# Two layers of attention: the causal mask leaves TensorE, for a table of GpSimd in layer 0 and an addition of VectorE in layer 1

## The chip, the cores and the metric

The kernel runs on one core of a Trainium2 chip. Its engines work side by side, each through its own list of instructions in order: TensorE (PE, with its weight loads PEld), VectorE (DVE), ScalarE (ACT), GpSimd (POOL) and SyncE (SP), which issues transfers. The metric is the device time of one execution in microseconds (us).

## What is computed

Eight sequences of 512 tokens with 128 features pass through two layers, each an attention and a feed-forward part, each part with its input added and then normalized. Cut to what matters:

```python
# layer 0: 16 heads of 8 features, relative positions clipped at 16, causal
scores = einsum('bhid,bhjd->bhij', q, k) + einsum('bhid,ijd->bhij', q, rel_k[rel_idx])
scores = where(triu(ones((n, n)), k=1), -inf, scores)
attn = softmax(scores / sqrt(8));  ctx = attn @ v + attn @ rel_v[rel_idx];  x = layernorm(x + ctx @ W_o + b_o)
x = layernorm(x + ffn0(x))                    # token shift, sigmoid gate, squared relu
# layer 1: 8 heads of 128 features, one shared k and v, causal
scores = einsum('bhtd,bsd->bhts', q, k1) * scale
scores = where(tril(ones((T, T))), scores, finfo.min)
x = layernorm(x + (softmax(scores) @ v1) @ Wo.T)
x = layernorm(x + moe(x))                     # 8 experts, the two best per token
```

## The kernel before

**Tiles and units.** A sequence is one batch step b (NB = 8). Queries are taken in TT = 4 tiles t of P = 128 rows, and only the keys up to the tile count: n = 128(t+1) columns, the last 128 of them being the block on the diagonal, where the mask matters. A unit of layer 0 is one head and one query tile, 64 per batch (HEADS); two heads make a pair p, 32 per batch (PAIRS). A unit w of layer 1 is one head and one tile, 32 per batch (U1).

**A unit of layer 0.** TensorE's scores() multiplies qs and ks (L632: 48 rows, bfloat16 in parts that make up float32) into one of two PSUM banks of psa, and adds the mask by a second product of an identity with the table causal (L634); that one announces score_mm. GpSimd's spread() makes for each pair the table corr (L507) of relative-position terms in the last 144 columns (128 for t = 0), in two buffers, two pairs ahead. VectorE's unit_max() adds corr to the scores in PSUM (L1109) and takes the negated maximum (L1113). ScalarE's exp0() writes the exponentials into prob (L922). TensorE turns them by transposes (L646), ScalarE (L942) and VectorE (L1143) copy the turned ones to probT, GpSimd's window() cuts out the band near the diagonal into pwin (L518, L521), and TensorE multiplies by the values (L662) and the band (L671, L676).

**A unit of layer 1.** scores1() multiplies q and k (L736) into one of two banks of psb and adds the mask by a product (L737). VectorE's max1() takes the maximum (L1189), ScalarE the exponential with its sum (L970), VectorE its reciprocal (L1194), ScalarE scales (L977), TensorE turns (L749) and multiplies by the values (L758). The output projection is L839.

**What sets the order.** Each engine's list is merged from two lists of steps by run_turns() and a table of numbers per engine (TENSOR_ORDER, SCALAR_ORDER, POOL_ORDER, VECTOR_ORDER): "a5 b3" is five steps of list a, then three of list b. List a is layer 0 of batch b: score, turn, band and value steps, and behind them the steps post and ln of its feed-forward part. List b is first the preparation of batch b+1 (steps pre 0 to 5: projections L774 to L777, the splitting of q and k into bfloat16 parts at L1266 to L1269 and L568 to L571, and 128 small products L788 whose result is copied at L998 and L1272), and then layer 1 of batch b-1 with its gating. Batch 0 has no layer 1 beside it; the last layer 1 runs without a layer 0. After that come the experts. An engine that waits in its list holds all that stands behind it.

## Time and profile before

| | us |
|---|---|
| median of 3 runs | 1887.54 (1887.45 to 1887.9) |
| the profiled execution | 1889.0 |
| its span, first to last instruction | 1887.2 |
| TensorE busy, matmuls | 1579.9 (84%) |
| TensorE busy, weight loads | 1117.8 (59%) |
| VectorE busy | 1135.0 (60%) |
| ScalarE busy | 878.3 (47%) |
| GpSimd busy | 688.8 (37%) |
| mean granted clock of TensorE | 0.896 |

The durations in this document are from the profiled execution; 1.8 us of its time lie outside the span. A share over the whole span is an average of unlike stages: seven periods in which layer 0 of one batch runs with layer 1 of the one before, a first period of layer 0 alone, a last one of layer 1 alone, and then the experts. So stretches of the span are read, not the shares above. A matmul's row covers its way through the array, and the next one starts before it ends; what a product takes of the engine is read from the starts.

### The profile page before, as it was taken

What the parts mean: (1) busy time and instruction counts of PE and PEld (TensorE: products, weight loads), DVE (VectorE), ACT (ScalarE), POOL (GpSimd) and SP (SyncE); (2) the same over time, 40 slices, a digit from 0 to 9 for tenths busy, and PEclk for the clock granted to TensorE, in tenths of its full rate; (3) what the DMA queues carried; (4) which work ended last, traced back from release to release, by engine and by line L of the source; (5) the groups of instructions that cost most, each with busy time, mean ns of one, the idle gap of its engine ahead of it and who ended that gap; (6) DMA issues with size and microseconds to landing.
All of it is one profiled execution on the core that took longest, in us unless ns stands there. A gap on an engine that the chain in (4) does not pass through costs nothing. (4 is left out here: it accounts for less than half of the span.)

```text
span 1887.2 us, 40037 instructions
## 1 busy us (share of the span) xinstructions
PE 1579.9 (84%) x13868; PEld 1117.8 (59%) x13868; DVE 1135.0 (60%) x3165; ACT 878.3 (47%) x2103; POOL 688.8 (37%) x1035
## 2 busy tenths in 40 slices
PE   5986999699969996999699969996999685998540
PEld 3554667467746774677467746773677364776330
DVE  4766765776577657765776577656765642333453
ACT  2542574257425742574257425742573271665220
POOL 4543331533153315332533253324321202443664
PEclk7997999799979996999799969996999797999775
DMA  4930000000010001000000000000000000221211
GB/s 162 408 123 23 19 1 19 34 16 4 18 35 14 6 18 35 12 8 18 35 12 7 18 29 10 10 18 12 2 1 2 27 1 15 59 60 43 73 57 47
DMA packets 59924, 71.23 MB, mean 38 GB/s; under 512 B 9168, under 2 KB 50128, under 8 KB 59600
## 3 DMA queue, kind: packets, MB, share of 16 engines
q1 hardware_dynamic: 51408, 58.18, 9.0%
q0 software_dynamic: 4096, 8.40, 1.5%
q8 instruction: 116, 1.90, 0.4%
q10 hardware_dynamic: 4224, 2.10, 0.4%
q14 instruction: 80, 0.66, 0.1%
HBM read 31.15 MB, written 37.49 MB: 36 GB/s over the span
## 5 line engine op out<-in xcount | busy, mean ns | idle before, releaser
L518 POOL TENSOR_TENSOR pwin<-probT,second_sb 128x256 f32<-128x256 f32 x256 | 166.3, 650 | 740.9 <-DVE probT L1143 739.8
L922 ACT ACTIVATE prob<-psa,negmax 128x384 f32<-128x384 f32 (+3 forms) x512 | 266.8, 527 | 149.8 <-DVE negmax L1113 145.9
L1109 DVE TENSOR_TENSOR psa<-psa,corr 128x144 f32<-128x144 f32 (+1 forms) x512 | 159.1, 311 | 207.8 <-PE psa L634 203.2
L1113 DVE TENSOR_REDUCE negmax<-psa 128x1 f32<-128x384 f32 (+3 forms) x512 | 251.5, 491 | 17.5
L646 PE MATMUL psa<-first_sb,prob 128*128 128x128 f32 x1280 | 236.7, 284 | 8.1 <-DVE probT L1143 4.3
L507 POOL TENSOR_TENSOR corr<-cN,second_sb 128x288 f32<-128x288 f32 (+1 forms) x256 | 197.4, 772 | 19.8 <-DVE psa L1109 12.0
L942 ACT ACTIVATE probT<-psa 128x128 f32<-128x128 f32 (+3 forms) x256 | 111.9, 437 | 190.9 <-PE psa L646 184.7
L662 PE MATMUL psa<-probT,vp 128*32 128x128 f32 x2560 | 192.8, 281 | 1.2 <-ACT ctx_all L929 0.9
L632 PE MATMUL psa<-ks,qs 48*128 48x384 bf16 (+3 forms) x512 | 162.2, 317 | 37.3 <-ACT prob L922 31.0
L758 PE MATMUL psb<-p1T,v 128*128 128x128 f32 x1280 | 187.6, 277 | 0.1
L736 PE MATMUL psb<-k,q 128*128 128x128 f32 (+3 forms) x512 | 185.7, 446 | 1.2 <-DVE q L1280 0.9
L646 PEld LDWEIGHTS psa<-first_sb,prob 128*128 128x128 f32 x1280 | 148.1, 145 | 50.9 <-issue 39.6
L977 ACT ACTIVATE p<-p,ri 128x128 f32<-128x128 f32 (+3 forms) x256 | 142.9, 559 | 66.3 <-DVE ri L1194 64.7
L758 PEld LDWEIGHTS psb<-p1T,v 128*128 128x128 f32 x1280 | 164.3, 193 | 3.0 <-issue 2.5
L1189 DVE TENSOR_REDUCE nm<-psb 128x1 f32<-128x128 f32 (+3 forms) x256 | 123.2, 481 | 55.6 <-PE psb L737 54.2
L970 ACT ACTIVATE p<-psb,nm 128x128 f32<-128x128 f32 (+3 forms) x256 | 133.5, 522 | 38.9 <-DVE nm L1189 34.1
L1143 DVE COPY probT<-psa 128x128 f32<-128x128 f32 (+3 forms) x256 | 123.9, 484 | 41.6 <-PE psa L646 39.9
L662 PEld LDWEIGHTS psa<-probT,vp 128*32 128x32 f32 x2560 | 121.9, 110 | 44.7 <-issue 39.8
L749 PE MATMUL psb<-first_sb,p 128*128 128x128 f32 x640 | 117.8, 282 | 10.0 <-ACT p1T L1024 5.9
L634 PE MATMUL psa<-causal,ident_b 128*128 128x128 bf16 x512 | 120.4, 235 | 0.0
L632 PEld LDWEIGHTS psa<-ks,qs 48*128 48x128 bf16 x512 | 47.8, 93 | 117.8 <-issue 56.9
L593 POOL TENSOR_TENSOR probT<-prob,qs 128x352 f32<-128x352 f32 x78 | 72.2, 929 | 105.0 <-ACT qs L1047 97.1
(212 smaller groups left out, 2706.7 us busy)
## 6 DMA issues: line engine op xcount, KB each, us to landing
sent<-x SPq DMA_DIRECT2D x37, 512.0 KB, 13.5
qk_parts<-p SPq DMA_DIRECT2D x16, 384.0 KB, 2.9
qs<-qk_parts SPq DMA_DIRECT2D x192, 32.0 KB
ks<-qk_parts SPq DMA_DIRECT2D x192, 32.0 KB
ks<-sent SPq DMA_DIRECT2D x78, 64.0 KB, 1.7
sent<-ks SPq DMA_DIRECT2D x78, 64.0 KB, 1.6
we_sb<-in_we SPq DMA_DIRECT2D x1, 4352.0 KB, 16.0
x_sb<-in_x SPq DMA_DIRECT2D x8, 256.0 KB, 2.7
```

Source lines behind the costliest of these rows:

```text
L507: pool.tensor_tensor(corr[:, p % 2, :, w0:WG, :], cN[:, b % 2, t, h:h + 2, :].unsqueeze(2).broadcast_to([P, 2, WG - w0, R]), near[:, w0:WG ...
L518: ins = pool.tensor_tensor(pwin[:, p % 2, :, 0:P], probT[:, p % 2, :, t, :], nearT[:, 0:P].unsqueeze(1).broadcast_to([P, 2, P]), ALU.mult)
L632: pe.matmul(scores_at(u)[:, 0:n], qs[s:s + KS, h // 2, P * t:P * t + P], ks[s:s + KS, h // 2, 0:n], start=True, stop=False)
L646: ins = pe.transpose(psa[:, TB, P * j:P * j + P], prob[:, u // 2 % 2, u % 2, P * j:P * j + P], ident[:])
L662: ins = pe.matmul(psa[s:s + STRIP, XB, P * t:P * t + P], vp[:, j, h + par, :], probT[:, p % 2, par, j, :], start=(j == 0), stop=False)
L736: pe.matmul(scores1_at(b, w)[:, 0:n], q1[:, h, P * t:P * t + P], k1[:, 0:n], start=True, stop=False)
L758: ins = pe.matmul(psb[:, XB, P * t:P * t + P], v1[:, j, :], p1T[:, w % 2, j, :], start=(j == 0), stop=(j == t))
L922: act.activation(prob[:, u // 2 % 2, u % 2, 0:n], scores_at(u)[:, 0:n], ACT.Exp, bias=negmax[:, u // 2, u % 2:u % 2 + 1]).then_inc(exp_don ...
L970: act.activation(p1[:, w % 3, 0:n], scores1_at(b, w)[:, 0:n], ACT.Exp, bias=nm1[:, w:w + 1], accum_out=rs1[:, w:w + 1]).then_inc(e1_done, 1)
L977: act.activation(p1[:, w % 3, 0:n], p1[:, w % 3, 0:n], ACT.Copy, scale=ri1[:, w:w + 1]).then_inc(n1_ready, 1)
L1109: dve.tensor_tensor(scores_at(u)[:, n - nw:n], scores_at(u)[:, n - nw:n], corr[:, u // 2 % 2, u % 2, w0:WG, :].rearrange("p w r -> p (w r) ...
L1113: dve.tensor_reduce(negmax[:, u // 2, u % 2:u % 2 + 1], scores_at(u)[:, 0:n], AX.X, ALU.max, negate=True).then_inc(max_ready, 1)
```

## The change

In layer 0 the product L634 is gone and the score product announces score_mm itself. The mask is added by GpSimd instead, to the diagonal block of corr in SBUF, in a new step bar() between spread() and VectorE's use; spread() now announces corr_made, and bar() announces corr_ready. In layer 1 the product L737 is gone, and max1() on VectorE first adds the mask to the last 128 columns of the scores in PSUM and then waits for its own addition before it takes the maximum. The four order tables are new; the tables for the last stages are as they were.

```diff
@@ block.gpsimd
-                                   ALU.mult).then_inc(corr_ready, 1)
+                                   ALU.mult).then_inc(corr_made, 1)
+
+            def bar(b, p):
+                pool.wait_ge(corr_made, units(b, PAIRS, p + 1))
+                diag = corr[:, p % 2, :, 1:WG, :].rearrange("p h w r -> p h (w r)")
+                pool.tensor_tensor(diag, diag, causal_f.unsqueeze(1).broadcast_to([P, 2, P]), ALU.add).then_inc(corr_ready, 1)
...
-                if kind == "score" and i < 2:
-                    spread(b, i)
+                if kind == "score" and i == 0:
+                    spread(b, 0)
+                    spread(b, 1)
+                if kind == "score" and i == 1:
+                    bar(b, 0)
+                    bar(b, 1)
                 if kind == "turn" and i % 2:
                     window(b, i // 2)
+                if kind == "turn" and i % 2 == 0 and i // 2 + 2 < PAIRS:
+                    bar(b, i // 2 + 2)
@@ block.tensor, scores
                 pe.matmul(scores_at(u)[:, 0:n], qs[s:s + KS, h // 2, P * t:P * t + P], ks[s:s + KS, h // 2, 0:n],
-                          start=True, stop=False)
-                pe.matmul(scores_at(u)[:, n - P:n], ident_b[:], causal[:], start=False, stop=True).then_inc(score_mm, 1)
+                          start=True, stop=True).then_inc(score_mm, 1)
@@ block.tensor, scores1
-                pe.matmul(scores1_at(b, w)[:, 0:n], q1[:, h, P * t:P * t + P], k1[:, 0:n], start=True, stop=False)
-                pe.matmul(scores1_at(b, w)[:, n - P:n], ident_b[:], causal[:], start=False, stop=True).then_inc(s1_mm, 1)
+                pe.matmul(scores1_at(b, w)[:, 0:n], q1[:, h, P * t:P * t + P], k1[:, 0:n], start=True, stop=True).then_inc(s1_mm, 1)
@@ block.vector, max1
                 dve.wait_ge(s1_mm, units(b, U1, w + 1))
+                dve.tensor_tensor(scores1_at(b, w)[:, n - P:n], scores1_at(b, w)[:, n - P:n], causal_f, ALU.add).then_inc(bar_added, 1)
+                dve.wait_ge(bar_added, units(b, U1, w + 1))
                 dve.tensor_reduce(nm1[:, w:w + 1], scores1_at(b, w)[:, 0:n], AX.X, ALU.max, negate=True).then_inc(m1_ready, 1)
@@ the first numbers of TENSOR_ORDER (SCALAR_ORDER, POOL_ORDER and VECTOR_ORDER are new in the same way)
-    a2 b2 a5 b3 a11 b1 a9 b1 a3 b1 a3 b2 a3 b2 a3 b2 a3 b2 a3 b1 a8 b3 a4 b3 a3 b1 a1 b2 a4 b1 a1 b2 a12 b2 a3 b3 a3
+    a2 b5 a2 b1 a5 b1 a1 b3 a3 b1 a1 b1 a1 b2 a3 b1 a1 b1 a2 b1 a6 b6 a2 b3 a3 b2 a1 b1 a3 b3 a1 b3 a3 b1 a1 b2 a1
```

The order at the start of a steady batch (the fourth), TensorE, before. L774 to L788 and L801 prepare the next batch:

```order
1182 L777 MATMUL psb<-first_sb,xT 128x128 x4
1183 L632 MATMUL psa<-ks,qs 128x128
1184 L634 MATMUL psa<-causal,ident_b 128x128
1185 L646 MATMUL psa<-first_sb,prob 128x128
1186 L632 MATMUL psa<-ks,qs 128x128
1187 L634 MATMUL psa<-causal,ident_b 128x128
1188 L646 MATMUL psa<-first_sb,prob 128x128
1189 L788 MATMUL psb<-qkT,rotk 64x32 x64
```

And now (L644 is the score product, L657 the turn, L798 the small products, L811 the turn of their result, L628 and L824 to L831 the input, keys, values and queries of layer 1):

```order
930 L787 MATMUL psb<-first_sb,xT 128x128 x4
931 L798 MATMUL psb<-qkT,rotk 64x32 x64
932 L644 MATMUL psa<-ks,qs 128x128
933 L657 MATMUL psa<-first_sb,prob 128x128
934 L811 MATMUL psb<-first_sb,cT 128x128 x8
935 L644 MATMUL psa<-ks,qs 128x128
936 L657 MATMUL psa<-first_sb,prob 128x128
937 L644 MATMUL psa<-ks,qs 128x256
938 L628 MATMUL psb<-first_sb,x 128x128 x4
939 L657 MATMUL psa<-first_sb,prob 128x128
940 L824 MATMUL psb<-yT,wk_sb 128x512
```

The preparation stands ahead of the third and fourth score products now, and layer 1 begins after the fifth. Layer 1's input stood behind the eleventh before.

GpSimd at the same place, before (L562 adds the output bias to the next input):

```order
320 L507 TENSOR_TENSOR corr<-cN,second_sb 128x2x128 [waits cN_ev]
321 L507 TENSOR_TENSOR corr<-cN,second_sb 128x2x128
322 L562 TENSOR_TENSOR xb<-x_sb,first_sb 128x512 [waits res_ready,x_in]
323 L507 TENSOR_TENSOR corr<-cN,second_sb 128x288 [waits near_added]
324 L568 TENSOR_TENSOR p<-qkT,p 128x512 [waits k_part,k_ev]
325 L569 TENSOR_TENSOR qkT<-qkT,p 128x512
326 L571 TENSOR_TENSOR p<-qkT,p 128x512 [waits k_split]
327 L518 TENSOR_TENSOR pwin<-probT,second_sb 128x2x128 [waits pT_ev_v,pT_ev_a]
```

And now (L508 is the multiplication, L516 the addition of the mask, L524 the window):

```order
413 L574 TENSOR_TENSOR xb<-x_sb,first_sb 128x512 [waits res_ready,x_in]
414 L508 TENSOR_TENSOR corr<-cN,second_sb 128x2x128 [waits cN_ev]
415 L508 TENSOR_TENSOR corr<-cN,second_sb 128x2x128
416 L516 TENSOR_TENSOR corr<-corr,second_sb 128x2x128 [waits corr_made] x2
417 L580 TENSOR_TENSOR p<-qkT,p 128x512 [waits k_part,k_ev]
418 L581 TENSOR_TENSOR qkT<-qkT,p 128x512
419 L583 TENSOR_TENSOR p<-qkT,p 128x512 [waits k_split]
420 L508 TENSOR_TENSOR corr<-cN,second_sb 128x288 [waits near_added]
421 L516 TENSOR_TENSOR corr<-corr,second_sb 128x2x128 [waits corr_made]
422 L524 TENSOR_TENSOR pwin<-probT,second_sb 128x2x128 [waits pT_ev_v,pT_ev_a]
```

The bias addition moved ahead of the first tables, the third table moved behind the splitting of k, and a mask addition stands behind every table.

VectorE there, before (L1098 ends the layer norm, L1109 and L1113 are one score unit, L1260 and L1262 read k and v):

```order
840 L1098 TENSOR_SCALAR x<-res_a,norm_a_mv,norm_a_yr 128x128 x3
841 L1109 TENSOR_TENSOR psa<-psa,corr 128x128 [waits corr_ready,score_mm]
842 L1113 TENSOR_REDUCE negmax<-psa 128x1 [waits near_added]
843 L1109 TENSOR_TENSOR psa<-psa,corr 128x128 [waits corr_ready,score_mm]
844 L1113 TENSOR_REDUCE negmax<-psa 128x1 [waits near_added]
845 L1260 TENSOR_SCALAR qkT<-psb,first_sb 128x512 [waits proj_mm]
846 L1262 COPY xT<-psb 128x512 [waits proj_mm]
```

And now (L1278 to L1281 split q, L1284 takes the result of the small products):

```order
906 L1108 TENSOR_SCALAR x<-res_a,norm_a_mv,norm_a_yr 128x128 x3
907 L1272 TENSOR_SCALAR qkT<-psb,first_sb 128x512 [waits proj_mm]
908 L1274 COPY xT<-psb 128x512 [waits proj_mm]
909 L1119 TENSOR_TENSOR psa<-psa,corr 128x128 [waits corr_ready,score_mm]
910 L1123 TENSOR_REDUCE negmax<-psa 128x1 [waits near_added]
911 L1278 TENSOR_TENSOR p<-qkT,p 128x512 [waits q_part,q_ev]
912 L1279 TENSOR_TENSOR yT<-qkT,p 128x512
913 L1281 TENSOR_TENSOR p<-yT,p 128x512 [waits q_split]
914 L1284 COPY cT<-psb 128x16x32 [waits c_mm]
915 L1119 TENSOR_TENSOR psa<-psa,corr 128x128 [waits corr_ready,score_mm]
```

One score unit stands ahead of the splitting instead of four.

## Rows read from the trace of the kernel before

**Rows 1.** Windows: bounds, length, busy us of PE PEld DVE ACT POOL, clock, DMA.

```profile
536.00:697.00 161.00, 154.25 (x1415) 107.66 (x1418) 107.63 (x281) 92.02 (x227) 58.40 (x98) 0.97 0.06 19
697.00:724.50 27.50, 15.40 (x191) 12.03 (x182) 18.08 (x67) 3.22 (x6) 8.46 (x10) 0.69 0.03 10
...
51.00:130.00 79.00, 73.08 (x731) 45.67 (x730) 58.54 (x142) 42.48 (x87) 41.86 (x78) 1.00 0.73 287
1500.00:1556.00 56.00, 47.87 (x312) 34.89 (x312) 25.66 (x78) 41.48 (x117) 0.00 (x0) 1.00 0.02 4
```

**Rows 2.** Waits of TensorE's matmuls, 536 to 697 us: sum, times, longest.

```profile
PE psa L632 <- ACT prob L922: 3.6, 1, 3.6
PE psb L616 <- issue: 1.0, 1, 1.0
```

**Rows 3.** Groups of instructions, whole span: busy us, mean ns, idle before.

```profile
L634 PE MATMUL psa<-causal,ident_b 128*128 128x128 bf16 x512 | 120.4, 235 | 0.0
...
L737 PE MATMUL psb<-causal,ident_b 128*128 128x128 bf16 x256 | 56.1, 219 | 0.0
```

**Rows 4.** Timeline of TensorE: start, duration, instruction, in a steady period.

```profile
623.21 0.22 PE L737 MATMUL psb<-causal,ident_b 128*128 128x128 bf16 x1
623.36 0.33 PE L632 MATMUL psa<-ks,qs 48*128 48x384 bf16 x1
623.62 0.23 PE L634 MATMUL psa<-causal,ident_b 128*128 128x128 bf16 x1
623.69 0.39 PE L646 MATMUL psa<-first_sb,prob 128*128 128x128 f32 x2
...
626.51 0.22 PE L737 MATMUL psb<-causal,ident_b 128*128 128x128 bf16 x1
626.57 0.50 PE L646 MATMUL psa<-first_sb,prob 128*128 128x128 f32 x3
```

**Rows 5.** Timeline of GpSimd in a steady period; in brackets the idle time before.

```profile
622.57 0.79 POOL L507 TENSOR_TENSOR corr<-cN,second_sb 128x288 f32<-128x288 f32 x1
625.60 0.64 POOL L518 TENSOR_TENSOR pwin<-probT,second_sb 128x256 f32<-128x256 f32 x1 [2.24 <-DVE probT L1143]
```

**Rows 6.** Timeline of GpSimd: an instruction that waits for the one before.

```profile
712.22 0.23 POOL L535 TENSOR_SCALAR norm_a_var<-norm_a_mv 128x4 f32<-128x4 f32 x1 [13.44 <-DVE norm_a_mv L1094]
712.53 1.05 POOL L537 TENSOR_TENSOR norm_a_yr<-norm_a_var,minus_half 128x4 f32<-128x4 f32 x1
```

**Rows 7.** Timelines of GpSimd and of VectorE in batch 0.

```profile
94.21 0.80 POOL L507 TENSOR_TENSOR corr<-cN,second_sb 128x288 f32<-128x288 f32 x1
...
93.71 0.32 DVE L1109 TENSOR_TENSOR psa<-psa,corr 128x144 f32<-128x144 f32 x1 [0.23 <-PE psa L634]
...
95.81 0.32 DVE L1109 TENSOR_TENSOR psa<-psa,corr 128x144 f32<-128x144 f32 x1
96.17 0.56 DVE L1113 TENSOR_REDUCE negmax<-psa 128x1 f32<-128x384 f32 x1
```

**Rows 8.** Timeline of VectorE: normalizing with GpSimd idle and with GpSimd busy.

```profile
713.89 1.11 DVE L1098 TENSOR_SCALAR x<-res_a,norm_a_mv,norm_a_yr 128x128 f32<-128x128 f32 x4
...
729.76 2.83 DVE L1098 TENSOR_SCALAR x<-res_a,norm_a_mv,norm_a_yr 128x128 f32<-128x128 f32 x4 [2.22 <-POOL norm_a_yr L537]
```

**Rows 9.** Groups by form: VectorE's addition to 128 columns of scores.

```profile
L1109 DVE TENSOR_TENSOR psa<-psa,corr 128x128 f32<-128x128 f32 x128 | 37.9, 296 | 50.0 <-PE psa L634 49.9
```

**Rows 10.** Waits, 1500 to 1556 us, layer 1 of the last batch alone.

```profile
DVE nm L1189 <- PE psb L737: 7.8, 15, 0.6
ACT p L970 <- DVE nm L1189: 6.5, 15, 0.7
```

**Rows 11.** Timelines of TensorE and VectorE at the start of a steady batch.

```profile
733.58 0.29 PE L632 MATMUL psa<-ks,qs 48*128 48x128 bf16 x1 [4.32 <-ACT prob L922]
...
735.74 3.64 PE L788 MATMUL psb<-qkT,rotk 32*64 32x32 f32 x128 [0.52 <-ACT qkT L994]
...
741.64 1.02 DVE L1272 COPY cT<-psb 128x512 f32<-128x512 f32 x1
```

25 lines of the change are left out of this document (13 added, 12 removed).

## The prediction

> **What bounds the kernel now.** I read three views in this order. First the windows of one steady period. One steady period, 188.5 us from batch to batch, has two parts: 161 us in which TensorE is busy 154.25 us at a granted clock of 0.97, and 27.5 us of layer norms, gating and feed-forward in which it is busy only 15.40 us [rows 1]. The reader should see that VectorE is busy 107.63 us and GpSimd 58.40 us of the 161, so both have room. Second the waits of TensorE in the long part: apart from one wait of 3.6 us near its start, before the second pair of score products, none is longer than 1.0 us [rows 2]. A busy share of pipelined matmuls can flatter, and this list is what says that TensorE is the bound there: whatever it doesn't have to issue moves the rest forward. In the short part a chain through VectorE, GpSimd and ScalarE decides, and the change leaves that chain alone. Third the timeline of TensorE, for the price of one mask product.
>
> **What the change takes away.** 512 mask products in layer 0 and 256 in layer 1, with 120.4 and 56.1 us of busy time [rows 3]. These 176.5 us are not what can be won, since each row holds the fill and drain that the next product overlaps. The price is the time from a product's start to the next one's: 623.62 to 623.69 after a layer-0 mask (0.07 us), 626.51 to 626.57 after a layer-1 mask (0.06 us) [rows 4]. The 0.26 us from the 384-column score product to the mask behind it stays: 0.16 of it are the 384 columns at 2.4 GHz, and the remaining 0.1 comes with changing from a 48-row product to a 128-row one (in the other direction 623.21 to 623.36 shows the same 0.1 [rows 4]), which the product that now follows has to do as well. So a steady batch saves 64 x 0.07 + 32 x 0.06 = 6.4 us. TensorE is busy 96% of the long part, so I count 6.1. Batches 1 to 7 run both layers together: 7 x 6.1 = **43 us**.
>
> **What it adds on GpSimd.** One addition per pair of heads over 2 x 128 columns, 256 in all, each behind a wait for the multiplication before it. Nearest rows: the 128x256 multiplication into pwin takes 0.64 us [rows 5], and GpSimd's wait for its own result costs 0.08 us (712.22 + 0.23 to 712.53) [rows 6]. So 0.72 us per pair. In a steady batch the engine then stands idle 2.24 us before the next window product [rows 5], and the addition stands in that gap; the 32 x 0.72 = 23 us are hidden, at no cost. The cover is thinnest in batch 0, where no layer-1 work stretches the pairs. There corr is finished at 94.21 + 0.80 = 95.01 and VectorE takes it at 95.81 [rows 7]: 0.80 of room for 0.72. It fits, with nothing left over. In the small tiles a pair comes every 2.1 us (93.7 to 95.8) and GpSimd's own work on one with two blocks becomes 0.64 + 0.24 + 0.79 + 0.72 less overlaps, 2.35 us; a dozen such pairs at 0.2 us are +2.4. The first corr of the batch comes later by a multiplication and an addition, +1.4. Against that stand 64 products in a stretch with TensorE busy 73.08 of 79 us [rows 1], 64 x 0.07 x 0.93 = -4.2, and a score that is ready a little earlier. Batch 0: **-1 us**, between -8 and +6.
>
> More GpSimd work could also slow VectorE. The row: four normalizing operations take 1.11 us with GpSimd idle and 2.83 us beside its table products [rows 8]. The additions to PSUM don't show it: one takes 0.30 to 0.32 us, whether alone or beside GpSimd [rows 7, 9]. The Trainium skill (GPSIMD Engine Reference, Specifications) says that GpSimd shares its SBUF interfaces with VectorE and contends with instructions in a two-port mode or with two SBUF inputs. By it the added work would cost 1.7 us a batch if one more such group of instructions met it. GpSimd is already busy beside that group in the trace, so the sum leaves this at nothing.
>
> **What it adds on VectorE.** 256 additions of 128 columns in PSUM. The layer-0 addition of that size takes 0.296 us [rows 9], and its wait before the reduction that follows it 0.04 us (95.81 + 0.32 to 96.17) [rows 7]. That is 0.33 us each, 32 x 0.33 = 10.6 us a batch: VectorE goes from 107.6 of 161 to about 118 of 155 us, 76%. Behind the waiting reduction queue the layer-0 additions and the copies of turned probabilities for which TensorE waits. While TensorE has a backlog these 10.6 us are hidden; if the cover goes, a batch pays up to 10.6. The new order packs layer-1 units 0 to 7 in between layer-0 scores 9 and 17, where they were spread over scores 17 to 36, so VectorE is densest there. I take 0.5 us a batch, **+3 us**.
>
> After batch 7's layer 0, layer 1 of the last batch runs alone, and there TensorE is not saturated (47.87 of 56 us) [rows 1]. In 15 of some 30 units the maximum waits for the mask product, and in 15 ScalarE's exponential waits for the maximum [rows 10]. The score is ready about 0.06 us earlier and the addition takes 0.33, so 15 x 0.27 = **+4 us**, between 0 and 32 x 0.33 = +10.6.
>
> **What it moves.** The order tables are new for four engines. Two places count. At a batch's start the preparation of the next batch comes ahead of layer-0 scores 2 and 3. Now TensorE waits 4.32 us before 733.58, the 128 small products start at 735.74 and VectorE takes their result only at 741.64, because it first does four score units and the splitting of q [rows 11]. In the new order VectorE reads k and v as soon as it has normalized (at 732.6), which by my estimate from these rows lets those products start near 734.8, and VectorE is ready for the result near 739.3. TensorE then waits some 5.5 us there instead of 4.3, and 1 to 3 us less later: a wash, between -2 and +2 us a batch. At the end the output projection of layer 1 (some 7 us of TensorE) moves ahead of the last two turns. It is the same work inside the same saturated stretch: nothing. GpSimd's xb addition now comes ahead of the first corr; VectorE is still normalizing, so nothing.
>
> **Sum.** -43 - 1 + 3 + 4 = -37 us on the profiled execution's 1889.0, 1852; the median of the runs shown lies 1.5 us below that execution: **1850 us**. With the bounds of batch 0 (-7, +7), the start (-14, +14), the last layer (-4, +7) and not all at once, 1838 to 1864.
>
> **The rivals.** (1) VectorE takes part of it back: if its additions show for 3 us a batch instead of 0.5, 7 x 2.5 = +18, and the result is 1864 to 1883. For it: the dense stretch. Against: the average of 76%. (2) More is won: if the 0.1 us for going from 48 to 128 rows went with the mask product, 64 x 0.1 x 7 = 45 us more, 1805; partly, below 1838. Against: the following product is also a full one. (3) Nothing: TensorE waits as long as it works less, because order and latencies hold the pace; 1884 to 1891. Against: the short list of waits. (4) Slower: layer 1's chain of maximum, exponential and division becomes the pace. All 256 additions then show, 84 us, less 43 won: +41 and 1930. It decides from the point at which more than half of the additions stand in the way. For it: the last layer alone, where half do. Against: elsewhere TensorE's work of layer 0 lies between a unit's steps. (5) Slower by the clock. The granted clock was 1.00 at TensorE shares of 93% and of 85% [rows 1], and fell to a mean of 0.69 only in the gap where the share is 56%. A thinned long part stays near 95%, so it should hold. If a tenth of the 161 us ran at 1.2 GHz, 16 us would do 8 us of work: +8 x 7 = 56, 1906; 12 us a batch eat the 6.1 won. [...] The trace grants full rate with fewer products than will be left.
>
> **How the numbers follow.** Forecast (1838 to 1864) 0.62; part lost (1) 0.14; more won (2) 0.10; nothing (3) 0.04; VectorE's chain (4) 0.06; clock (5) 0.04. About 0.2% is what a measurement of this kernel can tell from no change. Faster 0.86, same 0.04, slower 0.10. The range must leave out no more than 0.2: it drops (3) to (5), the upper fifth of (1) and the far half of (2): 1832 to 1878.
>
> **What would show it.** Right: periods of about 183 us; start-to-start from a score product to its successor still about 0.26 for 384 columns; GpSimd's additions at 0.64 us with VectorE never waiting for them outside batch 0; VectorE's addition at 0.30; the last layer longer by 4 us. Wrong: new waits of TensorE for turned probabilities in the long part (1), VectorE waiting for the addition on GpSimd, a clock row below 0.95 over the long part (5), or the step into the 128-row product gone (2).

## The result and the profile after

The changed kernel takes 1877.65 us (median of 5 runs, 1876.04 to 1879.53), the kernel before 1887.9 beside it: a ratio of 0.9947, interval 0.9932 to 0.9962. That is 10 us where 37 were forecast; 1850 was predicted, and the measured time lies at the very edge, inside by 0.35 us, of the range that went up to 1878. The profiled execution, 1877.65 us as well, gives these engine totals and these windows of the same three stretches as [rows 1].

```profile
PE 1545.3 (82%) x13100; PEld 1081.6 (58%) x13100; DVE 1206.6 (64%) x3421; ACT 876.8 (47%) x2103; POOL 871.8 (46%) x1291
```

Windows: bounds, length, busy us of PE, PEld, DVE, ACT and POOL, granted clock, DMA.

```profile
721.00:882.00 161.00, 151.85 (x1320) 104.41 (x1322) 116.58 (x313) 91.55 (x227) 81.88 (x131) 0.95 0.06 19
882.00:909.20 27.20, 15.15 (x190) 11.94 (x187) 18.03 (x67) 3.22 (x6) 8.42 (x10) 0.69 0.03 11
1500.00:1556.00 56.00, 46.91 (x306) 35.22 (x305) 27.95 (x86) 34.21 (x93) 0.00 (x0) 1.00 0.00 1
```

The two additions are 512 instructions more in these totals, on engines that are busy 46% and 64% of the span. 95 products are gone from the long part and the clock is 0.95 beside 0.97. Both windows are 161 us because they were set so; what tells is the period, 188.0 us here (721.4 to 909.4) beside 188.5. The first score products of batches 1 to 7 start at 157.9, 346.3, 534.3, 721.4, 909.4, 1097.5 and 1284.6 us; before they started at 157.4, 346.0, 536.0, 724.5, 914.8, 1103.3 and 1293.6. The mean period went from 189.4 to 187.8 us: 1.6 us a batch instead of some 6. Batch 0 is 0.9 us longer (29.8 to 157.9, before 30.2 to 157.4).

The additions behave much as the working said, but GpSimd's takes 0.73 us where 0.64 was taken. Groups of the page: busy us, mean ns of one, idle time before.

```profile
L508 POOL TENSOR_TENSOR corr<-cN,second_sb 128x288 f32<-128x288 f32 (+1 forms) x256 | 198.3, 776 | 21.3 <-DVE psa L1119 13.8
L516 POOL TENSOR_TENSOR corr<-corr,second_sb 128x256 f32<-128x256 f32 x256 | 186.5, 730 | 18.8
```

GpSimd's timeline in a steady batch shows the addition in the gap ahead of the next window product, which had 2.24 us in [rows 5]:

```profile
618.48 0.73 POOL L508 TENSOR_TENSOR corr<-cN,second_sb 128x256 f32<-128x256 f32 x1
619.29 0.73 POOL L516 TENSOR_TENSOR corr<-corr,second_sb 128x256 f32<-128x256 f32 x1
620.99 0.64 POOL L524 TENSOR_TENSOR pwin<-probT,second_sb 128x256 f32<-128x256 f32 x1 [0.96 <-issue]
```

VectorE's addition, by form in 721 to 882 us, and then its waits in the same stretch and in batch 0 (51 to 130 us): sum, times, longest.

```profile
L1199 DVE TENSOR_TENSOR psb<-psb,second_sb 128x128 f32<-128x128 f32 x32 | 9.2, 287 | 5.1 <-PE psb L747 5.1
```

```profile
DVE psa L1119 <- PE psa L644: 12.0, 21, 2.1
...
DVE psb L1199 <- PE psb L747: 5.1, 10, 0.7
```

```profile
DVE psa L1119 <- PE psa L644: 15.4, 31, 1.0
DVE psa L1119 <- POOL corr L516: 1.1, 6, 0.2
```

VectorE waits for GpSimd's addition 6 times in batch 0, for 1.1 us, and not at all in the steady batch; it waits for TensorE's scores in both. Before, it waited as long for GpSimd's table in the same stretch of batch 0:

```profile
DVE psa L1109 <- POOL corr L507: 1.1, 2, 0.6
```

Neither engine is the bound. TensorE's own waits, 721 to 880 us:

```profile
PE psb L798 <- ACT qkT L1004: 5.3, 1, 5.3
PE psb L811 <- ACT cT L1008: 1.2, 1, 1.2
PE psb L784 <- ACT xT L994: 0.7, 1, 0.7
PE psb L824 <- ACT yT L1014: 0.5, 1, 0.5
PE psa L657 <- ACT probT L952: 0.4, 1, 0.4
```

The waits of 5.3 and 1.2 us stand at the batch start, where 4.3 and 0.5 us were before; behind them none is longer than 0.5 us, and none could hold 4 us a batch. TensorE has 96 products fewer and is hardly earlier. The experiments ask where that went.

### The profile page after: what moved, and what is told of

Read it like the earlier page. It is cut to its first block, busy times and chain, and to the rows that moved or that the text cites. A ratio compares the mean times of both kernels' runs of the same rounds, so it can differ in the third digit from the quotient of the medians.

```text
span 1875.9 us, 39013 instructions
## 1 busy us (share of the span) xinstructions
PE 1545.3 (82%) x13100; PEld 1081.6 (58%) x13100; DVE 1206.6 (64%) x3421; ACT 876.8 (47%) x2103; POOL 871.8 (46%) x1291
## 4 chain that ended last, share of the span: by engine, by line
PE 72%; DVE 12%; POOL 6%; issue 4%; ACT 4%; DMA 1%; SPq 0%; POOLq 0%; DVEq 0%; ACTq 0%
PE psa L657 9%; PE psa L673 8%; PE psb L768 8%; PE psb L747 7%; PE psa L644 6%; PE psb L759 5%; PE psa L894 4%; PE psa L682 4%; PE psb L849 3%; PE psb L831 3%; PE psa L915 2%; POOL sent L592 2%; POOL vp L618 2%; DVE x L1108 2%; DVE bandT L1156 1%
## 5 line engine op out<-in xcount | busy, mean ns | idle before, releaser
L524 POOL TENSOR_TENSOR pwin<-probT,second_sb 128x256 f32<-128x256 f32 x256 | 163.8, 640 | 526.4 <-DVE probT L1153 419.8
L657 PE MATMUL psa<-first_sb,prob 128*128 128x128 f32 x1280 | 242.5, 288 | 10.1 <-ACT probT L952 4.0
L508 POOL TENSOR_TENSOR corr<-cN,second_sb 128x288 f32<-128x288 f32 (+1 forms) x256 | 198.3, 776 | 21.3 <-DVE psa L1119 13.8
L657 PEld LDWEIGHTS psa<-first_sb,prob 128*128 128x128 f32 x1280 | 149.7, 143 | 88.2 <-issue 63.2
L516 POOL TENSOR_TENSOR corr<-corr,second_sb 128x256 f32<-128x256 f32 x256 | 186.5, 730 | 18.8
L673 PE MATMUL psa<-probT,vp 128*32 128x128 f32 x2560 | 190.3, 279 | 3.2 <-ACT ctx_all L939 3.2
L768 PE MATMUL psb<-p1T,v 128*128 128x128 f32 x1280 | 190.3, 279 | 0.7
L644 PE MATMUL psa<-ks,qs 48*128 48x384 bf16 (+3 forms) x512 | 158.3, 313 | 13.1 <-ACT prob L932 8.0
L759 PE MATMUL psb<-first_sb,p 128*128 128x128 f32 x640 | 122.5, 289 | 11.6 <-ACT p1T L1034 6.8
L682 PE MATMUL psa<-pwin,second_sb 128*32 128x128 f32 x1024 | 106.6, 287 | 0.0
## 6 DMA issues: line engine op xcount, KB each, us to landing
we_sb<-in_we SPq DMA_DIRECT2D x1, 4352.0 KB, 16.3
```

Source lines behind the costliest of these rows:

```text
L508: pool.tensor_tensor(corr[:, p % 2, :, w0:WG, :], cN[:, b % 2, t, h:h + 2, :].unsqueeze(2).broadcast_to([P, 2, WG - w0, R]), near[:, w0:WG ...
L516: pool.tensor_tensor(diag, diag, causal_f.unsqueeze(1).broadcast_to([P, 2, P]), ALU.add).then_inc(corr_ready, 1)
L524: ins = pool.tensor_tensor(pwin[:, p % 2, :, 0:P], probT[:, p % 2, :, t, :], nearT[:, 0:P].unsqueeze(1).broadcast_to([P, 2, P]), ALU.mult)
L644: pe.matmul(scores_at(u)[:, 0:n], qs[s:s + KS, h // 2, P * t:P * t + P], ks[s:s + KS, h // 2, 0:n], start=True, stop=True).then_inc(score_ ...
L657: ins = pe.transpose(psa[:, TB, P * j:P * j + P], prob[:, u // 2 % 2, u % 2, P * j:P * j + P], ident[:])
L673: ins = pe.matmul(psa[s:s + STRIP, XB, P * t:P * t + P], vp[:, j, h + par, :], probT[:, p % 2, par, j, :], start=(j == 0), stop=False)
```

## The experiments

The ratios are to the kernel before, in runs beside it on the same chip, with 95% intervals. "Old order" and "new order" are the order tables of before and of after; where no mask is computed, the table and the expectation say so.

### What the order and the additions cost

The first eight runs are combinations of three parts of the change. Each starts from the changed kernel. Layer 0's product back (and GpSimd's addition out, its wait with it), with the same two lines for layer 1:

```
                 pe.matmul(scores_at(u)[:, 0:n], qs[...], ks[...],
-                          start=True, stop=True).then_inc(score_mm, 1)
+                          start=True, stop=False)
+                pe.matmul(scores_at(u)[:, n - P:n], ident_b[:], causal[:], start=False, stop=True).then_inc(score_mm, 1)
...
-                pool.tensor_tensor(diag, diag, causal_f.unsqueeze(1).broadcast_to([P, 2, P]), ALU.add).then_inc(corr_ready, 1)
```

A layer without a mask has neither the product nor the addition:

```
-                dve.tensor_tensor(scores1_at(b, w)[:, n - P:n], scores1_at(b, w)[:, n - P:n], causal_f, ALU.add).then_inc(bar_added, 1)
-                dve.wait_ge(bar_added, units(b, U1, w + 1))
```

The old order is the old text of the tables (TENSOR_ORDER and its neighbours). The expectations of the eight, in the order of the table below:

> The changed masks (layer 0 on GpSimd, layer 1 on VectorE) with the order tables of the kernel before. Three theories for the 30 us that the changed kernel did not win. Tables: the new order costs 4 us a batch, so with the old one the forecast gain shows, 1850 to 1858 us. VectorE: the 256 additions of layer 1 stand in the way; the old order spreads them wider, so 1870 to 1880. GpSimd: the mask addition in front of each window product delays the band and the turned probabilities; the order of GpSimd's own pair steps is the same in both tables, so 1875 to 1885.

> The new order tables with both masks still added by TensorE's products (as before), GpSimd's mask additions left out. Tables theory: slower than the kernel before by 4 us a batch, 1910 to 1920 us. VectorE theory and GpSimd theory: the tables cost nothing by themselves, 1884 to 1892.

> The new tables, layer 0's mask by GpSimd, layer 1's mask by TensorE's product as before; VectorE's 256 additions are gone. VectorE theory: TensorE's 64 x 0.07 us a batch are won in full, 1887.9 - 30 = 1858 us. GpSimd theory: nothing is won by layer 0's half, 1884 to 1890. Tables theory: like the changed kernel plus layer 1's mask products, about 1888.

> The new tables, layer 1's mask by VectorE, layer 0's mask by TensorE's product as before; GpSimd's 256 additions are gone. GpSimd theory: layer 1's half wins its 32 x 0.06 us a batch less 4 us in the last layer, 1887.9 - 13 + 4 = 1879 us. VectorE theory: 1887.9 - 13 + 31 + 4 = 1910 us. Tables theory: about 1908.

> The new tables with no causal mask at all: neither TensorE's products nor GpSimd's nor VectorE's additions are made, so all keys of a tile count. It shows what taking the products off TensorE is worth when nothing takes their place. If TensorE's 0.07 us per mask product come through, 7 x 6.1 + 4 us less than the same tables with the products (1.0041 of the kernel before): ratio 0.978, 1848 us. If latencies or the order hold the pace, above 0.990. If more than the start-to-start time is won, below 0.970.

> The new tables, layer 0's mask by GpSimd, layer 1 without any mask. Against the changed kernel (ratio 0.9947) it is the price of VectorE's 256 additions alone. VectorE theory (they take the missing 30 us): ratio 0.978 to 0.982. GpSimd theory: they cost their 4 us in the last layer and little else, 0.990 to 0.993.

> The new tables, layer 1's mask by VectorE, layer 0 without any mask. Against the changed kernel (ratio 0.9947) it is the price of GpSimd's 256 additions alone. GpSimd theory: they take 20 to 30 us, so the ratio is 0.979 to 0.984. VectorE theory: GpSimd's additions are hidden, 0.992 to 0.995. If both theories are wrong and the thinner TensorE work brings more time at half clock, both this kernel and the one without any mask show more than 31 us of half clock a period.

> The old tables with no causal mask at all. Against the kernel before it is TensorE's saving alone, in an order made for the masks. If the 0.06 to 0.07 us a product come through: ratio 0.977 to 0.980. If time at half clock grows, as in the changed kernel with these tables (37 to 41 us a period against 27 to 31): 0.985 to 0.992, with periods of 187 us or less only where half clock stays at 31 us.

| run | order | layer 0 | layer 1 | ratio | interval |
|---|---|---|---|---|---|
| e1_old_tables | old | GpSimd | VectorE | 0.9962 | 0.9942 to 0.9982 |
| e2_new_tables_alone | new | product | product | 1.0041 | 1.0027 to 1.0056 |
| e3_layer0_alone | new | GpSimd | product | 1.0026 | 1.0012 to 1.0040 |
| e4_layer1_alone | new | product | VectorE | 0.9990 | 0.9974 to 1.0006 |
| e5_no_masks | new | none | none | 0.9922 | 0.9905 to 0.9939 |
| e6_no_mask_layer1 | new | GpSimd | none | 0.9939 | 0.9923 to 0.9956 |
| e7_no_mask_layer0 | new | none | VectorE | 0.9931 | 0.9914 to 0.9948 |
| e8_no_masks_old_tables | old | none | none | 0.9885 | 0.9861 to 0.9909 |
| the changed kernel | new | GpSimd | VectorE | 0.9947 | 0.9932 to 0.9962 |

Whatever in the expectations puts the missing 27 us on GpSimd's or on VectorE's additions falls. In the new order both additions together cost 0.0025 (0.9947 less 0.9922), 4.7 us: some 3 for GpSimd's (against e7), 1.5 for VectorE's (against e6), each of the two within the intervals. The new order with the products left in costs 0.0041, 7.7 us. And all masks taken out with nothing in their place win 0.0119 in the new order (22.5 us) and 0.0115 in the old (21.7 us), not 43.

These differences give -22.5 + 7.7 + 4.7 = -10.1 beside the measured -10.3, but that is so by construction: each run between is added once and taken off once. Another way through the table has other terms: -21.7 for the removal in the old order, +14.5 for the additions there (e1 against e8), and then the new order wins 2.8 (0.9947 less 0.9962, within the intervals). So 7.7 us is the price of the new order beside the products, not a price in every kernel; without any mask it is 7.0 (e5 against e8). Layer by layer, layer 0's edit wins 0.0015 in the new order (e3 against e2) and layer 1's 0.0051 (e4 against e2). It is the worth of a removed product that was wrong, and more so in layer 0, which has two thirds of the products.

The traces say this more sharply. From the thirteenth score product of a batch to the last one the granted clock is 1.00 in every trace, and in one trace the six steady batches agree to 0.02 us. The stretch holds 51 mask products of layer 0 and 32 of layer 1 (27 in the new order). Its length in us, worked out from the starts:

| masks | old order | new order |
|---|---|---|
| both products | 118.55 (before) | 110.97 (e2) |
| layer 0 on GpSimd, layer 1's product | 117.27 (e11) | 109.81 (e3) |
| layer 0's product, layer 1 on VectorE | 116.71 (e12) | 109.37 (e4) |
| both additions | 115.34 (e1) | 108.20 (changed kernel) |
| none | 115.34 (e8) | 108.20 (e5) |

Both additions together cost nothing in this stretch, in either order. The removal is worth 3.2 and 2.8 us, where the forecast prices of 0.07 and 0.06 make it 5.5 and 5.2. Where VectorE's additions do show is the last layer: from the first product of batch 7's last feed-forward group to the output projection it takes 85.8 us in the changed kernel and 82.6 without them (e6), 85.7 in e7 and 81.8 in e5.

The whole periods are less plain. Values of 187.6 to 187.9 us recur in kernels with unlike work (most periods of e5, e6, e10 and e12, half of e7's), and 190.7 to 191.2 in e2, e3 and the last four of e11. What holds them there no run shows; a small difference of whole times between two such kernels, the additions' 4.7 us among them, needn't be the worth of an instruction.

One row doesn't fit this: in the old order the additions cost 0.0077, 14.5 us (e1 against e8). That is taken up below.

### The price of a mask product

Two runs change the products alone, in the kernel before: a second mask product in both layers, and one of 16 columns (112 of the mask's 128 columns are left out).

```
+                pe.matmul(scores_at(u)[:, n - P:n], ident_b[:], causal[:], start=False, stop=False)
                 pe.matmul(scores_at(u)[:, n - P:n], ident_b[:], causal[:], start=False, stop=True).then_inc(score_mm, 1)
```

```
-                pe.matmul(scores_at(u)[:, n - P:n], ident_b[:], causal[:], start=False, stop=True).then_inc(score_mm, 1)
+                pe.matmul(scores_at(u)[:, n - 16:n], ident_b[:], causal[:, 0:16], start=False, stop=True).then_inc(score_mm, 1)
```

> The kernel before, with every mask product of both layers issued twice (the order tables are the old ones; added twice, the mask's large negative number still makes the same zeros after the exponential). Removing all mask products from the old order gave 21.7 us where 43 were forecast from the start-to-start price of 0.07 and 0.06 us. Theory A (the price is right on a TensorE that has no gap to give, and a removed product only uncovers waits that lay under it): adding a second one costs the full 6.4 us per batch, +43 to +50 us, a ratio of 1.023 to 1.027, so up and down are not symmetrical. Theory B (a mask product simply costs TensorE half of what start-to-start says, because its weight load or its slot overlaps its neighbours): +20 to +25 us, 1.011 to 1.013. Theory C (most score products stand where TensorE waits for another engine anyway): under +10 us, below 1.005.

> The kernel before, old order tables, with each mask product cut to the first 16 of its 128 columns, added to the last 16 key columns of the tile (so 112 of the 128 mask columns are left out and the softmax sees wrong scores; the time is what is asked for). The identity is still loaded as weights, 128 by 128, for each of them. If the product's price is its columns (0.0533 us for 128 at 2.4 GHz, a sixth of it for 16): the time falls nearly as far as without any mask, to 1869 to 1874 us, 0.989 to 0.993. If its price is the weight load and the place in the row, and the load of the product behind it can no longer hide under so short a product: no gain, 0.998 to 1.002, start to start of the pair unchanged at about 0.06 us behind the score product.

The doubled mask gave 1.0196 (1.0177 to 1.0215), +37 us, between the two theories' numbers; the 16 columns gave 0.9954 (0.9936 to 0.9972), -9 us, between them too. The traces are sharper than the times. First one place of layer 0, at the same point of the order in three kernels: TensorE's timeline, start, duration, instruction. Before:

```profile
612.43 0.23 PE L632 MATMUL psa<-ks,qs 48*128 48x128 bf16 x1
612.59 0.23 PE L634 MATMUL psa<-causal,ident_b 128*128 128x128 bf16 x1
612.66 0.61 PE L749 MATMUL psb<-first_sb,p 128*128 128x128 f32 x4
613.10 0.27 PE L646 MATMUL psa<-first_sb,prob 128*128 128x128 f32 x1
```

Without the mask (e8_no_masks_old_tables):

```profile
612.63 0.23 PE L642 MATMUL psa<-ks,qs 48*128 48x128 bf16 x1
612.79 0.66 PE L757 MATMUL psb<-first_sb,p 128*128 128x128 f32 x4
613.28 0.27 PE L655 MATMUL psa<-first_sb,prob 128*128 128x128 f32 x1
```

With 16 columns (e10_mask_16_columns):

```profile
612.20 0.23 PE L632 MATMUL psa<-ks,qs 48*128 48x128 bf16 x1
612.36 0.18 PE L634 MATMUL psa<-causal,ident_b 128*128 128x16 bf16 x1
612.39 0.63 PE L749 MATMUL psb<-first_sb,p 128*128 128x128 f32 x4
612.87 0.27 PE L646 MATMUL psa<-first_sb,prob 128*128 128x128 f32 x1
```

From the score product to the group after the four transpositions it is 0.67 us before, 0.65 without the mask and 0.67 with 16 columns. The 0.07 us from the mask's start to the next start are there to be seen, and taking them away moves the next group by 0.02: the four transpositions now take 0.49 us instead of 0.44. The row of the weight loads (PEld) says why. Before, and then without the mask:

```profile
612.43 0.09 PEld L632 LDWEIGHTS psa<-ks,qs 48*128 48x128 bf16 x1
612.59 0.09 PEld L634 LDWEIGHTS psa<-causal,ident_b 128*128 128x128 bf16 x1
612.60 0.42 PEld L749 LDWEIGHTS psb<-first_sb,p 128*128 128x128 f32 x4
```

```profile
612.63 0.09 PEld L642 LDWEIGHTS psa<-ks,qs 48*128 48x128 bf16 x1
612.79 0.42 PEld L757 LDWEIGHTS psb<-first_sb,p 128*128 128x128 f32 x4
```

The four f32 loads of the transpositions begin 0.17 us behind the score product with the mask and 0.16 without it, and take 0.42 us in both. They are a chain of their own, and it doesn't begin earlier. The mask product ran beside the first of these loads; without it the first transposition starts 0.07 us sooner and the second waits 0.05 of that for its weights. The Trainium skill (TensorE: Matmul & The Clock Gate, Back-to-back issue gap) says that the spacing of a stream of load and matmul pairs "is set by *both* ops". The trace agrees: the same two products start 0.115 us apart behind a mask and 0.165 without one.

In layer 1 there is more to win. Before, the score product's row and the group after the turn (the rows between are [rows 4]), and then without the mask:

```profile
626.08 0.60 PE L736 MATMUL psb<-k,q 128*128 128x256 f32 x2
...
627.00 0.41 PE L671 MATMUL psa<-pwin,second_sb 128*32 128x128 f32 x4
```

```profile
625.83 0.60 PE L745 MATMUL psb<-k,q 128*128 128x256 f32 x2
626.26 0.49 PE L655 MATMUL psa<-first_sb,prob 128*128 128x128 f32 x3
626.68 0.41 PE L680 MATMUL psa<-pwin,second_sb 128*32 128x128 f32 x4
```

0.92 us against 0.85: all of the product's 0.06. Here the score product is one of 128 rows in f32 (layer 0's is of 48 rows in bf16), and the loads behind it begin while it runs (the transpositions' at 626.05, 0.21 us ahead of the first of them):

```profile
626.05 0.47 PEld L655 LDWEIGHTS psa<-first_sb,prob 128*128 128x128 f32 x3
```

The table is worked out from all starts of the same six steady batches of each trace, at full clock, by kind of score product and of what follows it. "Time" is the median time from the start of the score product to the second start behind the mask, so that the load is in it.

| edit | layer 0, 64 a batch | layer 1, 32 a batch |
|---|---|---|
| mask taken out | 0.016 to 0.021 us less | 0.055 to 0.065 less |
| mask cut to 16 columns | 0.000 to 0.002 less | 0.046 less ahead of 11 units, none ahead of the others, most of them transpositions |
| a second mask | 0.055 more | 0.055 more |

So a removed mask product is worth 0.019 us in layer 0 and 0.060 in layer 1, and an added one costs 0.055 in both. 64 x 0.019 + 32 x 0.060 = 3.1 us a batch, 22 in seven batches: measured 21.7 and 22.5, each with an interval of 4 to 5 us on either side. The other way 96 x 0.055 = 5.3 a batch, 37 in seven: measured 37. In the stretch from the thirteenth score product on, the same prices make 2.9 us for the removal (3.2 in the trace) and 4.6 for the second mask (122.79 beside 118.55, 4.2). The 16 columns come out at 11 x 0.046 x 7 = 3.5 us and measured 9 (5 to 12); 0.7 us a batch of that is in the stretch (117.87), the rest is open.

### One layer at a time in the old order

> The old order tables; layer 0's mask is added by GpSimd in corr, layer 1's mask stays a TensorE product. With both new masks the old tables gave 0.9962, and with no masks 0.9885: the two additions cost 14.5 us there, against 4.7 us with the new tables. If GpSimd's additions are what the old order leaves uncovered: layer 0 removes about two thirds of the products (about -14 us) and pays about 12, a ratio of 0.998 to 1.001. If VectorE's additions are: this kernel keeps its -14 us, 0.992 to 0.994, and is the best that computes all.

> The old order tables; layer 1's mask is added by VectorE in PSUM, layer 0's mask stays a TensorE product. If GpSimd's additions are what the old order leaves uncovered: this keeps layer 1's third of the gain, about -7 us, and pays 1 to 2 us, 0.996 to 0.998. If VectorE's are: -7 plus 12, 1.001 to 1.004.

Layer 0 alone gave 1.0014 (1.0003 to 1.0025), layer 1 alone 0.9955 (0.9940 to 0.9970), each just beside the range for the case that the old order leaves GpSimd's additions uncovered (0.998 to 1.001 and 0.996 to 0.998). But from the thirteenth score product on the additions cost nothing in this order either (115.34 us in e1 and e8). By the prices above layer 0's products are worth 64 x 0.019 x 7 = 8.5 us and layer 1's 13.4. Layer 1's edit keeps 8.5 of its 13.4 here, and by itself, in the old order, is within 0.001 of the whole change (0.9947). Layer 0's edit turns its 8.5 into a loss of 2.6. Something beyond products and additions takes part in layer 0's old order, and the clock is the candidate: between the first scores of neighbouring batches e11 has 41.0 us at a granted clock of 0.50 in each of its last four periods, of 191.1 us; before there are 27.3 to 30.7 in 188.5 to 190.3 us. In e1_old_tables a period with 30.7 us takes 187.0, and those with 37.5 to 41.0 take 188.9 to 190.1 (188.9 with 41.0 and 190.1 with 37.5, so the sum of half-clock time alone doesn't set it).

### The clock, tested

In the changed kernel TensorE has three long waits at a batch start. Here it doesn't stand in them but runs products that nobody uses, into a bank that is free then. The same three places are filled in the old order, though there the third, ahead of the 128 small products, is a wait of only 0.5 to 0.7 us, and the wait of 3.6 to 4.3 us stands ahead of the third score product:

```
+            def warm(bank, times):
+                for _ in range(times):
+                    pe.matmul(bank, ident_b[:], causal[:].unsqueeze(1).broadcast_to([P, 4, P]), start=True, stop=True)
...
                 if kind == "slot" and i == 0:
+                    if b < NB - 1:
+                        warm(psa[:, 1, :], 12)
                     pe.wait_ge(gate_s, units(b, NGATE, 18))
...
+                    warm(psa[:, 1, :], 10)
                     pe.wait_ge(mix_v, units(b, 4, 4))
...
                 if kind == "pre" and i == 4:
+                    if b:
+                        warm(psb[:, XB, :], 14)
                     pe.wait_ge(q_ev, b + 1)
```

> The changed kernel, with 12, 10 and 14 products of 512 columns (identity by the mask, into a PSUM bank that nothing uses then, 0.213 us each at full clock by 512 columns at 2.4 GHz) ahead of TensorE's three long waits of a batch start, of 4.9, 4.2 and 5.7 us. They end before the awaited signal if the clock is full (2.6, 2.1 and 3.0 us), and up to 0.3 us late if it is half. Theory K (the time at granted clock 0.5 costs what follows it): the second half-clock stretch of each batch start (13.7 to 17 us, TensorE busy in most of it) goes or shrinks, and with it 3 to 5 us of each of 7 periods: 1842 to 1857 us, 0.976 to 0.984 of the kernel before. Theory N (the half clock goes along with waits that others set, and costs nothing of its own): time within 2 us of the changed kernel, or 1 to 3 us later by late products, 0.994 to 0.997.

> The kernel before with the same filling of TensorE's waits as the run beside it. Theory K: it gains as well, 3 to 5 us per batch, 1853 to 1867 us, 0.981 to 0.989. If the growth of the half-clock time is what ate the change's gain, the gap between this and the changed kernel with the filling is near the forecast 37 us; if the cover of the weight loads and the tables ate it, the gap stays at 10 to 15 us. Theory N: 1.000 to 1.002.

> The changed kernel with 18, 15 and 20 such products ahead of the three waits (3.8, 3.2 and 4.3 us at full clock, 7.7, 6.4 and 8.5 at half). Theory K: if the smaller filling leaves a part of the half-clock stretches, this takes more of it, and is 5 to 15 us faster than the smaller one; where the clock is still low ahead of a wait the products end 2 to 3 us late, so it may be no faster. Theory N: late by up to 2 to 3 us per wait, 1890 to 1930 us.

> The changed instructions in the old order of the tables, with the smaller filling of the three waits. Without filling this order gave 0.9962, with periods of 187.0 us where 30.7 us were at half clock and 189 to 190 where 37 to 41 were. Theory K: all periods come to the short kind or below, under 184 us, 0.973 to 0.981, at or ahead of the changed kernel with the filling. Theory N: 0.996 to 0.998.

> No causal mask in either layer (left out: the time is what is asked for), the old order, and TensorE's three waits filled with 12, 10 and 14 products as in the kernels beside. Without filling this was 0.9885 (1869 us), and the same with both additions 0.9962. With filling the additions' kernel is at 0.988 (1868 us). If the additions' 14.5 us in the old order were the clock's time, this run lands within 5 us of that, 1863 to 1867 us, 0.985 to 0.988, and the removal of all mask products is worth no more than 22 to 26 us of the forecast 43 even with nothing in their place and the clock kept. If the additions have a cost of their own there, this run gains as they did, 1852 to 1858 us, 0.980 to 0.984.

> The changed instructions in the old order with fillings of 12 and 10 products as before, and the third, of 14, moved from ahead of the rotated keys' products to ahead of the batch's first score product (batches 1 to 5), where TensorE stands 5.05 us in the old order. If the half clock that is left around the batch start (14 us per batch) still costs: 2 to 6 us faster than the kernel with the filling at the old place (1867.8), 1862 to 1866 us, 0.985 to 0.987. If it costs nothing there, within 2 us of it.

| kernel | without filling | with filling | half clock, us a period, without and with |
|---|---|---|---|
| before | 1 | 0.9993 (0.9982 to 1.0005) | 29.0, 13.1 |
| changed kernel | 0.9947 | 0.9920 (0.9899 to 0.9940) | 30.7, 19.3 |
| the same, more filling (e15) | | 0.9930 (0.9910 to 0.9950) | 15.9 |
| changed, old order (e1, e16) | 0.9962 | 0.9880 (0.9854 to 0.9906) | 38.1, 14.2 |
| no masks, old order (e8, e17) | 0.9885 | 0.9853 (0.9829 to 0.9876) | 34.1, 14.2 |
| e16 with the third filling ahead of the scores (e18) | | 0.9873 (0.9855 to 0.9890) | 21.0 |

In e13 and e16 neither theory's number came out (0.9920 and 0.9880, between K and N both times), and e15 was not late as theory N had it.

In the kernel before, more than half of the half-clock time goes and the time stays, but this doesn't show that the half clock was free, since the third filling costs time of its own there. No wait is left between it and the small products:

```profile
733.43 4.53 PE L623 MATMUL psb<-causal,ident_b 128*128 128x512 bf16 x14
737.90 2.07 PE L794 MATMUL psb<-qkT,rotk 32*64 32x32 f32 x128
```

They start 14.3 to 16.3 us after the batch's first score product, and 10.3 to 11.2 without filling. On the other side they take 2.07 us instead of the 3.64 of [rows 11], and from the fifth score product to the ninth it is 4.8 to 4.9 us instead of 6.6 to 7.2. The two sides, 3.5 to 5.9 us later and 3.4 to 4.0 us quicker, nearly cancel in 0.9993; which of the theories holds for this kernel stays open.

In the changed kernel the fillings end inside their waits:

```profile
724.12 3.19 PE L635 MATMUL psb<-causal,ident_b 128*128 128x512 bf16 x14
730.53 3.10 PE L804 MATMUL psb<-qkT,rotk 32*64 32x32 f32 x128 [3.23 <-ACT qkT L1011]
```

Of the 17.1 us at half clock ahead of a steady batch 6.8 are left (e13, the last five), and the mean period is 187.7 us where it was 187.8: those cost nothing. The second stretch, with TensorE busy, is still 13.7 us in the last four periods of e13, so what it costs in the new order isn't tested.

In the old order with both additions the filling wins 0.0082, 15.5 us, its own cost included; that is somewhat more than the 10 that the additions had cost there beyond their own 5. Its periods came down from 189.0 to 186.3 us on the mean, short of the 184 that theory K gave. Here the clock's part can be seen: from the ninth score product to the thirteenth it takes 8.0 us at full clock, and 10.7 to 11.2 where 6.8 to 8.9 us of it are at 0.50. The long kind stands in five of the six steady batches of e1, and in one of e16 (11.2, in its longest period, 189.0 us). Moving the third filling (e18) gave the same time with 21.0 us at half clock instead of 14.2. But there the small products are no longer held up (7.2 to 10.3 us after the first score product, 14.2 to 16.5 in e16), so two things changed at once, and it isn't shown that the rest of the half clock is free. The windows of e1_old_tables around a batch start show what is special:

```profile
702.70:719.80 17.10, 6.44 (x27) 4.90 (x27) 11.66 (x57) 1.79 (x3) 7.26 (x8) 0.50 0.06 19
719.80:726.60 6.80, 3.95 (x21) 2.38 (x20) 4.71 (x15) 0.60 (x1) 5.83 (x9) 1.00 0.09 29
726.60:750.50 23.90, 20.43 (x199) 12.18 (x200) 17.27 (x38) 10.13 (x22) 16.68 (x21) 0.50 0.13 46
```

and those of e16_warm_old_tables:

```profile
696.20:711.20 15.00, 10.70 (x41) 5.44 (x42) 12.28 (x61) 0.83 (x2) 3.92 (x5) 0.77 0.03 10
711.20:745.00 33.80, 25.89 (x248) 15.54 (x247) 22.59 (x52) 11.85 (x25) 25.44 (x32) 0.83 0.13 44
```

The first half-clock stretch of 17 us is one in which TensorE is busy 6.44 us and waits for others, like the one that e13 cut short at no gain. The second is 23.9 us with TensorE busy 20.43: there it costs. Of that second kind the kernel before has 13.7 us in this batch (10.2 in others), and the changed kernel 17.1 (10.2 to 17.1). The row of before, and then the row of after:

```profile
733.60:747.30 13.70, 13.09 (x172) 8.42 (x172) 10.64 (x23) 6.14 (x14) 8.70 (x10) 0.50 0.21 76
727.90:745.00 17.10, 12.21 (x157) 9.44 (x158) 11.53 (x21) 5.94 (x13) 9.72 (x11) 0.50 0.17 63
```

e16_warm_old_tables, 1867.77 us, beats both kernels: 0.9880 against the changed kernel's 0.9947, while computing the same. It is the changed kernel's instructions in the old order, with the three fillings. It is also 7.5 us ahead of the new order with the fillings (e13, 0.9920). And e17 closes the account: with the same fillings on both sides, the removal of all masks is worth 0.9993 less 0.9853, 26 us (21 to 32), and both additions cost 0.0027, 5 us and within the intervals (3.8 us of it in the last layer alone, 85.9 beside 82.1). So most of the additions' 14.5 us in the old order was the clock's, and 43 us are not there even with nothing in the masks' place.

## Why the prediction was wrong

The direction was right, and the size was off by 27 us; that the range still held the time is luck, since it was wide for other reasons than the one that came. Point by point:

**The step that failed** is the price: "The price is the time from a product's start to the next one's", 0.07 and 0.06 us, and behind it "a steady batch saves 64 x 0.07 + 32 x 0.06 = 6.4 us". Layer 1's 0.06 was right (measured 0.055 to 0.065). Layer 0's 0.07 was worth 0.019. Start to start of the mask and its follower was read correctly; what it leaves out is how the follower's own spacing to the next product changes. Both of the prediction's rows, 623.69 and 626.57, are turns behind a mask; only one start further on shows that the first had a 48-row product ahead and would give most of its gain back. The term shrank from -43 to -22 us, 21 of the 27. The other half of the reading held: from a 384-column score product to its successor it is 0.264 us without the mask, 0.26 as said, so rival (2) falls.

**"At the end the output projection ... nothing" and "a wash, between -2 and +2 us a batch"**: the order with the products in it costs 7.7 us (e2). In the traces its steady periods are 191.1 us beside 189.4 and batch 0 is 3.1 us longer, and 3.1 us come back behind batch 7's first score product. It is inside its bounds but not the nought that was taken. Places: where TensorE waited 4.32 us and then 0.52 at a batch start [rows 11], it waits 5.3 and 1.2 in the changed kernel; with the new order alone 4.6 and then 1.7. That is 1.5 us more; that this is the whole cause is argued from one batch and not shown.

**GpSimd's additions** ("0.72 us per pair", hidden in the steady batch, -1 in batch 0): the instruction takes 0.73 us, not 0.64, and 0.08 of waiting come before it (618.48 + 0.73 to 619.29), so 0.81. In the steady batch it is hidden, as said. Batch 0 is 0.9 us longer in all instead of 1 shorter, but not by these additions: in the new order it takes 128.1 and 128.2 us with them (changed kernel, e6) and 130.0 and 129.9 without (e7, e5). Its 64 products are worth 1.2 us by the price found, not 4.2. The 3 us by which the whole times differ are within the intervals, and no trace shows a place for them.

**VectorE's additions** (0.33 us each, 0.5 us a batch, and +4 in the last layer): 0.287 us for the instruction, and nothing from the thirteenth score product on. The +4 was about right: against no mask they cost 3.2 and 3.9 us in the last layer alone (e6, e7 against e5 above), against the products 2.3 (83.5 us before, 85.8 now). The whole times make it 1.5 us, with an interval that holds both. ScalarE's exponential waits for the maximum 18 times between 1500 and 1556 us, for 7.9 us, where it was 15 times and 6.5 us [rows 10], though the layer's output projection already starts at 1549.6 in this kernel:

```profile
ACT p L980 <- DVE nm L1201: 7.9, 18, 0.9
```

**The clock** (rival 5): the long part came out at 0.95 and not below, as said. What the prediction didn't see is that the clock falls elsewhere than "only in the gap": in the kernel before it is 0.50 from 733.60 to 747.30 us, with TensorE busy 13.09 of the 13.70. How long this stretch is changes with the order and with the instructions, 13.7, 17.1 or 23.9 us in the batches shown.

With the measured terms put in, the sum is -22 + 5 + 8 = -9, against -10.3; only the -22 comes from elsewhere than the differences of whole times. Of the rivals, (1), the part lost to VectorE, has the measured time in its 1864 to 1883, and for the wrong reason; none named the weight loads.

## What to carry to other kernels

The start-to-start time behind a short TensorE product is what one more of them costs, not what one less returns. Before pricing a removal, look at the loads: where the follower's loads can't begin earlier (behind the 48-row score product here), the follower's second product takes back what its first one gained; measure from the product ahead to the second start behind. And price a new order with the old instructions, in a run of its own, and again with the new ones: here it cost 7.7 us with the products, 7.0 with no masks, 7.5 with additions and fillings, and won 2.8 (within the intervals) with the additions alone, where the old order had the long half-clock stretch. A filling has a price too, wherever the wait that it stands in is shorter than the filling.

## What the runs showed of the hardware

Loads behind a score product of 48 rows in bf16 start with the product that they belong to (612.59 and 612.59 for load and product of the mask, 612.79 and 612.79 for the transposition without it), and those behind one of 128 rows in f32 start 0.21 us ahead of it (626.05 and 626.26). Whether the rows or the type make the difference no run separates. The same removed instruction is worth 0.019 us behind the one and 0.060 behind the other. A product of 16 columns starts its follower 0.03 us later instead of 0.07, and behind it the second transposition starts 0.143 us after the first and not 0.115: in layer 0 its cost is the same as that of 128 columns.

TensorE at a granted clock of 0.50 for 17 us costs nothing while it is busy 6 to 7 of them (mean periods of 187.8 us and, filled, 187.7 in the new order). Where it is busy 20 of 24 it costs: the work from the ninth score product to the thirteenth takes 10.7 to 11.2 us with 6.8 to 8.9 of them at 0.50, and 8.0 at 1.00, in the old order, and filling wins 15.5 us in the whole kernel. Waits ahead of such a stretch can be filled with products into a free bank: from 700 to 750 us the granted clock is 0.59 in e1_old_tables and 0.83 in e16_warm_old_tables. The Trainium skill (TensorE: Matmul & The Clock Gate, What's actually happening) has the clock follow recent activity. The clock rows agree. The whole time moved clear of the intervals in one of the four kernels that were filled; in the kernel before, the filling's own cost hides what the clock gave.
